# Key and query norms moved behind the pairs, decays moved between the convolution taps, and two-bank taps for the values

**Profiler page.** How to read it: one execution, slowest core, us unless ns; L and a number is a source line. 1 busy time by engine, 2 the same in 40 slices (tenths; PEclk the granted TensorE clock), 3 DMA queues, 4 the chain that set the end, 5 groups by cost and what they waited for, 6 DMA issues and landing times.

```text
span 141.9 us, 4677 instructions; the slowest of 8 cores (135.4 to 141.9 us)
## 1 busy us (share of the span) xinstructions
PE 115.5 (81%) x2033; PEld 69.4 (49%) x2062; DVE 100.8 (71%) x290; ACT 68.3 (48%) x120; POOL 12.2 (9%) x18
## 2 busy tenths in 40 slices
PE   0028999777798999999979997979999999998420
PEld 0024467323367333344554466567777776756210
DVE  0777569975969999999989474133047868899971
ACT  3027765999777566659940001023364546711220
POOL 3000000000000000000000000000005050661500
PEclk9999999999999999888865555599999999999975
DMA  3995000000000499999000000000000000000005
GB/s 101 183 288 204 2 0 0 0 5 0 0 18 5 109 217 222 213 231 194 9 7 5 0 5 5 0 5 5 5 0 5 5 5 5 5 0 0 0 2 148
DMA packets 4212, 7.83 MB, mean 55 GB/s; under 512 B 736, under 2 KB 3168, under 8 KB 3680
## 3 DMA queue, kind: packets, MB, share of 16 engines
q1 hardware_dynamic: 4192, 7.54, 21.9%
HBM read 6.94 MB, written 0.59 MB: 53 GB/s over the span
## 4 chain that ended last, share of the span: by engine, by line
PE 68%; ACT 12%; DVE 9%; DMA 3%; issue 3%; POOL 2%; DVEq 1%; SPq 0%; ACTq 0%
PE ps L927 23%; PE ps L967 13%; PE ps L1125 7%; PE ps L1098 6%; PE ps L1064 5%; PE ps L1113 4%; PE ps L1045 3%; DMA xin<-in_x_dram 3%; PE ps L1156 3%; ACT region_norm L385 2%; ACT region_conv L374 2%; ACT region_norm L379 1%; ACT region_norm L389 1%; PE ps L932 1%; DVE ttb L867 1%
## 5 line engine op out<-in xcount | busy, mean ns | idle before, releaser
L967 PE MATMUL ps<-hid,wdown 128*128 128x512 f32 x36 | 24.4, 774 | 0.0
L609 DVE SCALAR_TENSOR_TENSOR region_conv<-ps,vecs,region_conv 128x506 f32<-128x506 f32 (+2 forms) x24 | 17.0, 739 | 1.2 <-ACT region_conv L368 1.2
L927 PE MATMUL ps<-xnT,wup 128*128 128x512 f32 x36 | 17.6, 652 | 0.0
L478 ACT ACTIVATE region_wu<-ps 128x384 f32<-128x384 f32 x8 | 3.9, 490 | 27.5 <-PE ps L1098 27.5
L400 ACT ACTIVATE hid<-ps 128x512 f32<-128x512 f32 x18 | 10.7, 596 | 6.3 <-PE ps L927 6.3
L927 PE MATMUL ps<-hn,wproj 128*128 128x512 f32 x24 | 12.6, 651 | 0.2 <-DVE hn L595 0.2
L328 POOL TENSOR_TENSOR omr<-oms,small 128x8 f32<-128x8 f32 x4 | 1.6, 390 | 116.4 <-DVE oms L807 116.4
L797 DVE TENSOR_TENSOR inv_turned<-gdiag,ps 128x128 f32<-128x128 f32 x8 | 2.3, 283 | 12.9 <-PE ps L1113 12.9
L927 PEld LDWEIGHTS ps<-xnT,wup 128*128 128x128 f32 x36 | 6.1, 198 | 10.6 <-ACT hid L400 9.9
L932 PE MATMUL ps<-cst,region_first 128*128 128x128 f32 x8 | 2.0, 431 | 9.8 <-DVE region_first L570 9.8
L927 PE MATMUL ps<-region_first,cst 128*128 128x512 f32 x12 | 7.9, 778 | 2.0 <-ACT esums L448 1.4
(11 more groups left out here) (154 smaller groups left out, 220.1 us busy)
## 6 DMA issues: line engine op xcount, KB each, us to landing
gates<-scratch_gate_dram SPq DMA_DIRECT2D x4, 512.0 KB, 8.7
region_first<-scratch_gate_dram SPq DMA_DIRECT2D x4, 512.0 KB, 15.0
wup<-in_wup_dram SPq DMA_DIRECT2D x1, 576.0 KB, 7.7
wdown<-in_wdown_dram SPq DMA_DIRECT2D x1, 576.0 KB, 9.0
xin<-in_x_dram SPq DMA_DIRECT2D x2, 256.0 KB, 3.9
out_dram<-xin SPq DMA_DIRECT2D x2, 256.0 KB, 2.5
cst<-in_consts_dram SPq DMA_DIRECT2D x1, 416.0 KB, 5.5
hid<-in_wproj_dram SPq DMA_DIRECT2D x1, 388.0 KB, 5.7
```

The costliest lines, as they stand in the source:

```text
L609: ins = dve.scalar_tensor_tensor(out=to, in0=src, scalar=w, in1=to, op0=ALU.mult, op1=ALU.add)
L927: pe.matmul(bank(*job), lhs, rhs, start=True, stop=True).then_inc(filled(*job), 1)
L967: ins = pe.matmul(bank("yT", hf), wdown[:, m * P:(m + 1) * P], hid[:, n * HALF:(n + 1) * HALF], start=(m == 0), stop=(m == BLKS - 1))
```

**Old kernel.**

- median of 3 runs: 144.02 us (143.75 to 144.51)
- profiled execution, its own time: 143.66 us
- its span on the slowest core: 141.9 us (all cores 135.4 to 141.9)
- PE busy: 115.5 us, 81% of the span
- DVE busy: 100.8 us, 71%
- ACT busy: 68.3 us, 48%
- POOL busy: 12.2 us, 9%
- granted TensorE clock, mean by core: 0.890 (slowest core) to 0.973
- granted clock, slowest core, 0 to 55 us: 1.00
- 55 to 60, 60 to 70, 70 to 75, 75 to 90 us: 0.86, 0.81, 0.64, 0.50

**Computes.**

```python
xn = layernorm(x)
# attention part
h = rmsnorm(layernorm(xn, g, b), w)
q = causal_conv_silu(h @ Wq, cq); k = causal_conv_silu(h @ Wk, ck); v = causal_conv_silu(h @ Wv, cv)  # 4 taps
q = q * rsqrt(sum(q*q) + EPS) * Kd**-0.5        # per head of 32
k = k * rsqrt(sum(k*k) + EPS)
g = -exp(A_log) * softplus(h @ Wa + dt_bias); beta = sigmoid(h @ Wb)
for t in range(256):                            # per sequence and head; S is 32 x 64
    S = S * exp(g_t)
    S = S + k_t[:, None] * ((v_t - k_t @ S) * beta_t)[None, :]
    o_t = q_t @ S
o = rmsnorm(o) * silu(h @ Wg)
x1 = xn + o @ Wo
attn = gelu(layernorm(x1) @ W2 + b2) + x1
# feed-forward part: 2 shared and 16 routed experts, the best 4 of 16 by softmax
ffn = sum_shared(gelu(xn @ up) @ down) + sum_routed(gate * (gelu(xn @ up) @ down))
out = x + attn + ffn
```

**Change tried.** The keys and queries go into the pairs without their norms. The keys' squared lengths are read off the diagonal of the pairs and put into the scales of the rows and columns of the inverse, partly by GpSimd. The queries' squared lengths are summed by narrow products of TensorE among the hidden blocks, turned into columns, and enter the norm of the output as its epsilon. The sums for the decays come before the pairs' projections, and their upper triangle is made very negative by one more product into the same bank, in place of the mask on VectorE. The last projection of the values stands between the pairs. For the values, the first two taps of VectorE are taken over both banks in one instruction.

```diff
+QTOK_AT, QCOL_AT = 6, 10
...
     for q in range(PARTS):
-        put(4 + q, "pairs", q)
+        put((6, 7, 4, 5)[q], "pairs", q)
+    put(5, "qtok")
+    put(4, "qcol")
...
# GpSimd
+            def key_scales():
+
+                pool.wait_ge(ssq_ready, 1)
+                chain[0] += 1
+                pool.tensor_tensor(r_col[:, :], ssq_col[:, :], k_(K_MHALF).broadcast_to([P, NCH]), ALU.pow) \
+                    .then_inc(pool_chain, 1)
+                pool.wait_ge(cols_ready, 1)
+                pool.wait_ge(*copied("sums"))
+                pool.wait_ge(pool_chain, chain[0])
+                chain[0] += 1
+                pool.tensor_tensor(beta_r[:, :], cols[:, NCH:2 * NCH], r_col[:, :], ALU.mult).then_inc(pool_chain, 1)
+                pool.tensor_tensor(f_r[:, :], esums[:, 0:NCH], r_col[:, :], ALU.mult).then_inc(scales_ready, 1)
+                pool.wait_ge(pool_chain, chain[0])
+                pool.tensor_tensor(beta_rr[:, :], beta_r[:, :], r_col[:, :], ALU.mult).then_inc(scales_ready, 1)
...
# ScalarE
             last_tap(0)
-            take_xnT(0)
-            take_xnT(1)
-            last_tap(1)
             act.wait_ge(zabs_ready, 1)
             act.activation(zexp[:, :], zabs[:, :], ACT.Exp, scale=-1.0).then_inc(zexp_ready, 1)
...
-            act.preload_act_table_set("silu_and_others")
-            silu(0)
-            squares(0)
-            silu(1)
-            squares(1)
-            act.preload_act_table_set("natural_log_exp_and_others")
-            l2_scale(0)
-            act.wait_ge(*copied("router"))
-            act.activation(er[:, :], lsh, ACT.Exp).then_inc(er_ready, 1)
-            l2_scale(1)
+            last_tap(1)
+            take_xnT(0)
+            take_xnT(1)
             act.wait_ge(*full_of("sums"))
             act.activation(esums[:, :], bank("sums")[:, 0:3 * NCH], ACT.Exp).then_inc(emptied("sums"), 1)
             exp_of("decay", decay)
+            act.wait_ge(*copied("router"))
+            act.activation(er[:, :], lsh, ACT.Exp).then_inc(er_ready, 1)
+            exp_of("fromst", fromst)
+            act.preload_act_table_set("silu_and_others")
+            silu(0)
             last_tap(2)
+            silu(1)
+            act.preload_act_table_set("gelu_and_others")
+            last_tap(3)
             act.wait_ge(*full_of("gateT"))
             act.activation(gateT[:, :], bank("gateT")[:, 0:P], ACT.Copy).then_inc(emptied("gateT"), 1)
-            exp_of("fromst", fromst)
-            last_tap(3)
-            act.preload_act_table_set("gelu_and_others")
+            query_squares()
...
# VectorE
+            def convolve_whole(b4):
+
+                cv = conv[b4].rearrange("p (s t) -> p s t", t=T)
+                b = place["qkv", b4, 0][0]
+                raw = ps[:, b:b + 2, :].rearrange("p h (s t) -> p (h s) t", t=T)
+                last = 0
+                for i in range(PAD):
+                    w = vecs[:, V_CONV + TAPS * b4 + i:V_CONV + TAPS * b4 + i + 1]
+                    if i == 0:
+                        dve.wait_ge(tap_ready[b4], 2)
+                    else:
+                        dve.wait_ge(dve_chain, last)
+                    if i < PAD - 1:
+                        to = cv[:, :, PAD - i:T]
+                        last = mark(dve.scalar_tensor_tensor(out=to, in0=raw[:, :, 0:T - PAD + i], scalar=w, in1=to,
+                                                             op0=ALU.mult, op1=ALU.add))
+                        yield
+                for hf in range(2):
+                    to = cv[:, 2 * hf:2 * hf + 2, 1:T]
+                    dve.scalar_tensor_tensor(out=to, in0=raw[:, 2 * hf:2 * hf + 2, 0:T - 1], scalar=w, in1=to,
+                                             op0=ALU.mult, op1=ALU.add).then_inc(emptied("qkv", b4, hf), 1)
+                    yield
...
-            scale_one(0)
             select_experts()
-            scale_one(1)
-            dve.wait_ge(*copied("decay", 1))
-            dve.tensor_tensor(chunks(decay), chunks(decay), bc_mid(cst[:, C_UPTO:C_UPTO + C], NCH), ALU.mult) \
-                .then_inc(decay_masked, 1)
...
-            values = itertools.chain(convolve(2), convolve(3))
+            values = itertools.chain(convolve_whole(2), convolve_whole(3))
...
-            beta4 = lane_b[:, :].rearrange("p (b i) -> p b i", b=2)
+            beta4 = lane_brr[:, :].rearrange("p (b i) -> p b i", b=2)
+            at_ = mark(dve.tensor_scalar(ssq[:, :], lane_a[:, 0:N:C + 1], EPS, None, ALU.add))
+            run(values, 1)
+            dve.wait_ge(dve_chain, at_)
+            at_ = mark(dve.reciprocal(rsq[:, :], ssq[:, :]))
+            dve.transpose(ssq_col[:, :], ssq[:, :]).then_inc(ssq_ready, 1)
+            dve.wait_ge(dve_chain, at_)
+            at_ = mark(dve.tensor_tensor(lane_brr[:, :], lane_b[:, :], rsq[:, :], ALU.mult))
+            run(values, 1)
...
# TensorE
-            sums_of("decay", C_LATER)
-            project(3)
-            pe.wait_ge(gate_ready, 2)
-            room("gateT")
-            pe.transpose(bank("gateT")[:, 0:P], gfull, ident).then_inc(filled("gateT"), 1)
-            sums_of("fromst", C_HEAD)
+            pe.wait_ge(above_ready, 1)
+            over = bc_mid(above[:, :], HALF // C)
+            for hf in range(2):
+                room("decay", hf)
+                pe.matmul(bank("decay", hf), ident, over, start=True, stop=False)
+                pe.matmul(bank("decay", hf), cst[:, C_LATER:C_LATER + P], half(mcum, hf), start=False, stop=True) \
+                    .then_inc(filled("decay", hf), 1)
+            for hf in range(2):
+                one(("fromst", hf), cst[:, C_HEAD:C_HEAD + P], half(mcum, hf))
+            project(2)
...
+                if q < 2:
+                    one(("qkv", 3, q), wproj[:, 3 * P:4 * P], half(hn[:, :], q))
+                if q == 1:
+                    pe.wait_ge(gate_ready, 2)
+                    room("gateT")
+                    pe.transpose(bank("gateT")[:, 0:P], gfull, ident).then_inc(filled("gateT"), 1)
...
+            def query_sums():
+
+                pe.wait_ge(sq_ready, 2)
+                room("qtok")
+                for t in range(TILES):
+                    ins = pe.matmul(bank("qtok")[:, t * H:(t + 1) * H], sq[:, t * P:(t + 1) * P],
+                                    cst[:, C_HEAD:C_HEAD + P:C], start=True, stop=True)
+                ins.then_inc(filled("qtok"), 1)
...
             for n in range(len(STEPS)):
+                if n == QTOK_AT - 2:
+                    query_sums()
+                if n == QCOL_AT - 2:
+                    query_columns()
                 up(n)
```

More of the change, by code:

```diff
@@ L72, in bank_plan @@
                    (6, ("qkv", 0, 0)), (7, ("qkv", 0, 1)), (4, ("ab",)), (0, ("qkv", 1, 0)), (1, ("qkv", 1, 1)),
-                   (5, ("router",)), (2, ("qkv", 2, 0)), (3, ("qkv", 2, 1)), (4, ("columns",)), (6, ("l2", 0, 0)),
-                   (7, ("l2", 0, 1)), (5, ("l2", 1, 0)), (6, ("l2", 1, 1)), (4, ("sums",)), (7, ("decay", 0)),
-                   (4, ("decay", 1)), (0, ("qkv", 3, 0)), (1, ("qkv", 3, 1)), (5, ("fromst", 0)), (6, ("fromst", 1))):
+                   (5, ("router",)), (4, ("columns",)), (4, ("sums",)), (2, ("decay", 0)), (3, ("decay", 1)),
+                   (6, ("fromst", 0)), (7, ("fromst", 1)), (2, ("qkv", 2, 0)), (3, ("qkv", 2, 1)),
+                   (0, ("qkv", 3, 0)), (1, ("qkv", 3, 1)), (5, ("gateT",))):
         put(b, *job)
-    put(4, "gateT")
     for q in range(PARTS):
-        put(4 + q, "pairs", q)
+        put((6, 7, 4, 5)[q], "pairs", q)
+    put(5, "qtok")
+    put(4, "qcol")
     for n, (b2, hf) in enumerate(((0, 0), (0, 1), (1, 0), (1, 1))):
@@ L172, in build @@
         lane_b = sb("lane_b", NCH)
+        beta_r, f_r, epsq = (sb(n, NCH) for n in ("beta_r", "f_r", "epsq"))
         lmax, esum, erec = (sb(n, TILES) for n in ("lmax", "esum", "erec"))
@@ L192, in build @@
         norm_ = sb("region_norm", 4 * N)
-        sq = [norm_[:, n * N:(n + 1) * N] for n in range(2)]
-        l2 = [norm_[:, (2 + n) * N:(3 + n) * N] for n in range(2)]
+        sq = norm_[:, 0:N]
+        ssq, rsq, lane_brr, ssq_col, r_col, beta_rr, qtok, above = (
+            norm_[:, 2 * N + n * NCH:][:, 0:NCH] for n in range(8))
         kv, qg, kcol = norm_[:, 0:NCH * KV_W], norm_[:, 3 * N:4 * N], hn
@@ L260, in build @@
         act_ready = [sem(f"silu{b}_ready") for b in range(4)]
[L261 to L265, removed]
+        above_ready = sem("above_ready")
+        sq_ready, ssq_ready, scales_ready = sem("squares_ready"), sem("key_sums_ready"), sem("key_scales_ready")
+        kcol_ready, kend_ready, kgcol_ready = (sem(n) for n in ("kcol_ready", "kend_ready", "kgcol_ready"))
         at_ready, pt_again = sem("at_ready"), sem("pt_again_ready")
@@ L335, in out_norm @@
                 cut = slice(8 * m, 8 * m + 8)
-                rsqrt_into(orr[:, cut], oms[:, cut], omr[:, cut], K_EPS).then_inc(orr_ready, 1)
+                chain[0] += 1
```

(121 more changed lines are left out.)

1 line of the change is left out of this document (added).

**Estimate beforehand.** Three engines share one path: ScalarE paces up to the pairs, then TensorE runs without gaps. Up-products 2.2 us earlier against 2.1 us of query work sum to about zero after the gate projections; forecast 143.5 us, range 141.3 to 145.6.

**Outcome.** Slower: a run takes 2.3% more time than it did.

| | |
|---|---|
| changed kernel, median of 4 runs | 148.62 us (146.54 to 150.38) |
| kernel before, median of 4 runs | 144.26 us (143.75 to 145.01) |
| ratio | 1.0233, 95% interval 1.0155 to 1.0311 |
| profiled execution after | 146.54 us, spans of the cores 139.4 to 144.8 us |

The mean of the eight spans in the profiles rose from 138.1 to 142.9 us.

The account below looks back on a forecast made before the run.

Parts of the forecast that it names:

- Where the moved sums begin: Ahead of the pairs: masked cumulation at 26 to 27 us, before 30.26, as the gates' chain runs between the keys' taps.
- the six wide products: TensorE behind the masked cumulation: six full-width passes, two new, at 0.95 us each, last decay out near 32.7 us.
- Pairs 3.2 us earlier, at 37.9: After the last decay: ScalarE's exponential, table load (1.28 us), some 3.4 us of SiLU and last taps, then the pairs.
- Up-products 2.2 us earlier: After the pairs: two projections (1.8 us) now between the pairs leave the up-products a lead of only 2.2 us.
- Query work of 2.1 us among the up-products, sum about zero at the merges: Queries' sums and sixteen turned columns add 2.1 us to gapless TensorE; about zero at the end of the gate projections.
- The lead of VectorE: VectorE's transposes, from 47.14 us on, end about 2 us sooner; a little may survive before the first chunk.
- The other side: Query work in the up-products, where the clock already falls: denser stretch, half clock sooner, 146 us; slower by over 0.5%: 0.27.

**Why the prediction was wrong.**

The main cause of the slowdown is TensorE's granted clock in the part ahead of the up-products. The change takes full-width products away from where they stood and leaves two thin places, one of a 1.25 us wait and products of 16 columns, one of 3.75 us without any work. At the first the clock fell from 2.4 GHz (granted 1.00) to 1.2 GHz (0.50) on all eight cores, at the second on seven, which the kernel before never showed ahead of 55 us. With six full-width products added in just these places, whose results nobody reads, the changed kernel took 142.13 us, 0.9945 of the kernel before (143.18) on the same chip, where without them the ratio had been 1.0233. Two other variants of the changed kernel on that chip, both without added products, stayed slow: with the mask back on VectorE the ratio was 1.0256, without the query sums 1.0248.

- **Where the moved sums begin.** Forecast: the masked cumulation at 26 to 27 us in place of 30.26. It began at 25.4, a little earlier still. But the forecast put the six wide products right behind it, and the cumulation's own 1.2 us and 0.8 us of narrow sums came in between. The two errors cancel, which is luck.
- **Pairs 3.2 us earlier, at 37.9.** This is the step that failed. The six wide products ahead of them were taken at 0.95 us each, the price at full clock, and they came at up to 1.87. The pairs started at 41.57 on the slowest core and 40.7 on average, against 41.1 before. On a core of the kernel with the six added products that kept the clock, the same six took 0.87 us each and the pairs started at 37.95; the rest of the forecast's path, an exponential, a table load and some 3.4 us of SiLU and last taps, was right there. What it had wrong was the clock.
- **Up-products 2.2 us earlier.** They started 2.6 us later on average (49.1 against 46.5), 4.1 later on the slowest core. The first two blocks of pairs (1.93 and 1.79 us for 64 products in place of 1.03) and the first of the two projections between them (2.00 in place of 0.95) ran at half clock. On the core that kept the clock they started at 44.38, 2.1 us earlier than the old average.
- **Query work of 2.1 us among the up-products, sum about zero at the merges.** The size was right: 1.68 and 0.37 us in the chain. Without it the stretch from the up-products to the merges took 20.1 us, and 22.3 with it, both at full clock. The sum was nearly right too: on the four cores of the six-product kernel that kept the clock, the merges began at 67.0 us on average, beside 66.6 in a run of the old kernel that kept it up to there. Taking the query work out was not enough to mend the loss: the kernel still took 146.83 us (ratio 1.0248), since the two early falls stayed (the second on seven cores) and a longer stretch at half clock took the gain back.
- **The lead of VectorE.** It was to be 2 us at its transposes. It was a lag of 4.4 us on the slowest core (51.55 against 47.14) and of 2.8 on average, as the pairs that feed it came late.
- **The other side.** The prediction named the clock, and a time of 146 us by it, but put the fall into the dense stretch of the up-products, with density as the reason. It was the other way round: the up-products ran at 1.00 on the slowest core from 50 to 75 us, and the clock fell where TensorE had been thin or idle. That its 146 us lies near the measured 146.54 is luck. The forecast of 143.5 us and its range of 141.3 to 145.6 were made for a sum at full clock.

The Trainium skill, in "TensorE: Matmul & The Clock Gate", section "What's actually happening", says that the default state is the throttled one and that activity releases it. The trace agrees: 0.50 while the pairs ran behind 3.75 us without work, 1.00 when four wide products filled that time. The first fall came without idleness as well, on four cores of the six-product kernel.

The late stretch at half clock was there before the change, 7 to 20 us long on five cores, and 7 to 17 us long on seven after it. In the kernel before, two added products between the merges brought 142.88 to 140.93 us. It does decide how much of an early gain or loss reaches the end, and it differs between cores of one run. Of the 4.8 us by which the mean span grew, 2.6 were there when the up-products began, 1.4 more when the merges began and 0.7 more at the first solve. Two parts taken out of the change, the wide mask products and the query sums, moved the merges forward by 2.3 and 2.8 us and the time by nothing that could be measured.

Open is why all eight cores of the old kernel's profile were granted 0.81 from 56 us on, four of them for 6 us and four for 15, while the changed kernel's profile had this on four cores for 5 us and those of the later runs on none. It makes the old kernel look slower in its profile than it is at full clock: from the up-products to the merges the old kernel took 20.8 to 21.8 us in that profile, and 19.9 us at full clock. Open is also what lets some cores of one run keep the clock and others lose it.

**What to carry to other kernels.**

When a change takes wide matrix products off a stretch of TensorE, or moves them together, price what runs behind the hole at half clock too: here VectorE's masked cumulation began nearly 5 us earlier (25.39 against 30.26) and its transposes more than 4 us later. Look at the granted clock by core before believing a sum of durations, and fill such holes with wide work that is needed anyway, or with products that nobody reads, each hung on a step of the engine that is waited for so that none delays the work behind it. Six such products of some 0.9 us each, on an engine that waited anyway, took the ratio from 1.0233 to 0.9945, and two in the old kernel to 0.9849. They do not hold the clock on every core.

**What the runs showed of the hardware that had not been expected.**

A TensorE that is busy by the page is not thereby at full clock: from 80 to 90 us it was busy for 10.0 of 10.0 us with products of 32 rows and single full-width ones between them, at a granted 0.50. Cores that run the same program differ: near 42 us seven of eight were granted 0.50 in the changed kernel and one 1.00, though it too had stood idle for 3.74 us. GpSimd's power took 5.42 us for 32 columns and 1.64 us for 8, where a product or sum took 0.25 to 0.39 us:

```profile
55.40 5.42 POOL L354 TENSOR_TENSOR region_norm<-region_norm,small 128x32 f32<-128x32 f32 x1 [53.50 <-DVE region_norm L763]
```

It was off the path here: the row scales that need it were taken at 66.40 us, and it had ended at 60.8.
